# GpSimd makes three of the eight candidate levels of the first feed-forward

## The diff under test

GpSimd writes levels 3, 4 and 5 as 16-bit halves, ScalarE 6 and 7, VectorE 0, 1 and 2. The selection of a piece and the next low bits additionally wait for GpSimd's writes.

```diff
-ACT_CAND = 3
+POOL_CAND, ACT_CAND = 3, 2
...
-        FIRST = LUT // 2 - ACT_CAND
+        FIRST = LUT // 2 - ACT_CAND - POOL_CAND
...
         @block.gpsimd
...
+            def side_levels(p):
+                u, w = p % 2, width(p)
+                buffer_free(pool, p)
+                pool.wait_ge(bit_done, p + 1)
+                for j in range(FIRST, FIRST + POOL_CAND):
+                    words = lev[u][:, j, 0:w].bitcast(U16)
+                    for h in range(2):
+                        pool.tensor_scalar(words[:, h::2], m0[u][:, 0:w], less[:, j, h:h + 1], half_of[:, j, 0, h:h + 1],
+                                           ALU.mult, ALU.add).then_inc(side_done, 1)
+
+            pool.wait_ge(tab_done, 3)
+            side_levels(0)
             pool.wait_ge(stats, 2 * TT + 1)
             pool.tensor_tensor(rstd[:, :], ve[:, :], half[:, :], ALU.pow).then_inc(rstd_done, 1)
+            for p in range(1, PIECES):
+                side_levels(p)
...
             def candidates(p):
...
-                for j in range(FIRST, LUT // 2):
+                for j in range(FIRST + POOL_CAND, LUT // 2):
...
             def bit0(p):
...
                     dve.wait_ge(cand_done, 2 * ACT_CAND * (p - 1))
+                    dve.wait_ge(side_done, 2 * POOL_CAND * (p - 1))
...
             def select(p):
...
                 dve.wait_ge(cand_done, 2 * ACT_CAND * (p + 1))
+                dve.wait_ge(side_done, 2 * POOL_CAND * (p + 1))
```

More of the change, by code:

```diff
@@ L157, in quantised_ffn @@
         bit_done = s_.sem("bit_done")
-        upper_done, mask_done, cand_done = s_.sem("upper_done"), s_.sem("mask_done"), s_.sem("cand_done")
+        upper_done, mask_done, cand_done, side_done = (s_.sem(n) for n in ("upper_done", "mask_done", "cand_done", "side_done"))
         look = s_.sem("look")
```

## The program it belongs to

```python
def _L0_ffn_ref(x, lut, gate_idx, up_idx, down_idx):      # x (4, 512, 512), INTER 1376, LUT_SIZE 16
    def _ghost_linear(x, idx, lut):
        w = lut[idx]
        return jnp.einsum('bsh,oh->bso', x, w)
    gate = _ghost_linear(x, gate_idx, lut)
    up = _ghost_linear(x, up_idx, lut)
    h = jax.nn.silu(gate) * up
    return _ghost_linear(h, down_idx, lut)

x = x + 0.5 * ffn(layernorm(x))
x = x + attention(layernorm(x))
x = x + 0.5 * ffn(layernorm(x))
```

## The kernel as it stood

| | |
|---|---|
| median of 3 runs | 1242.33 us (1241.41 to 1258.18) |
| the profiled execution: its time | 1249.32 us |
| its span on the slowest core, core 1 | 1247.6 us |
| spans of the 8 cores | 1215.1 to 1247.6 us |
| end of the first feed-forward on core 1 | about 251.5 us |
| from 80 to 120 us: busy PE, DVE, ACT, POOL | 27.80, 39.33, 38.47, 0.00 us |
| granted TensorE clock from 80 to 120 us | 0.74 |

### One profiled run, no edit

One profiled execution on the slowest core, in us unless ns is written; L12 is line 12 of the kernel. 1 busy time (PEld: TensorE's weight loads), 2 busy tenths in 40 slices (PEclk: granted clock), 3 DMA queues, 4 the chain that ended last, 5 costly groups with the idle time before them and its releaser, 6 DMA issues. The chain is left out here.

```text
span 1247.6 us, 15776 instructions; the slowest of 8 cores (1215.1 to 1247.6 us)
## 1 busy us (share of the span) xinstructions
PE 987.9 (79%) x4311; PEld 616.3 (49%) x4311; DVE 900.9 (72%) x2347; ACT 603.6 (48%) x1547; POOL 611.7 (49%) x708
## 2 busy tenths in 40 slices
PE   1677667769999991688789888788888788759998
PEld 1222223248888880254455455455545444416484
DVE  5999989867888883387676776578878986874210
ACT  6999998546656550544444444234433442303010
POOL 0000000045555532777777666789999989631000
PEclk9877777789999996689897898677877985858999
DMA  3421221122955829334442556326353534109300
GB/s 84 167 86 68 72 89 59 42 68 88 259 165 182 225 73 241 96 100 126 141 141 91 136 144 203 122 92 210 125 188 119 203 128 152 68 1 359 134 1 17
DMA packets 117320, 157.92 MB, mean 127 GB/s; under 512 B 5760, under 2 KB 96992, under 8 KB 111856
## 3 DMA queue, kind: packets, MB, share of 16 engines
q1 hardware_dynamic: 115216, 138.55, 35.4%
q10 hardware_dynamic: 2016, 18.35, 4.5%
HBM read 129.97 MB, written 26.92 MB: 126 GB/s over the span
## 5 line engine op out<-in xcount | busy, mean ns | idle before, releaser
L1245 ACT ACTIVATE sc_X<-sc_pX,sc_mask 64x16 f32<-64x16 f32 (+4 forms) x768 | 138.6, 274 | 108.2 <-PE sc_pC L1141 104.8
L1177 PE MATMUL sc_pW<-sc_busy 128*128 128x512 bf16 x498 | 168.3, 469 | 24.0 <-DVE sc_KN L1425 24.0
L529 POOL TENSOR_TENSOR pr_wl<-ab_w,pr_wh 128x512 fp32r<-128x512 f32 x80 | 103.3, 1302 | 96.4 <-ACT pr_wh L601 96.4
L306 ACT ACTIVATE f_lev<-f_m,f_half_of,f_less 128x1024 uint16<-128x1024 int32 (+2 forms) x102 | 137.4, 1456 | 12.7 <-PE f_po L266 6.8
L257 PE MATMUL f_pgu<-f_xnT,f_lev 128*128 128x512 f32 (+1 forms) x176 | 101.6, 743 | 48.0 <-DVE f_lev L363 48.0
L1315 DVE TENSOR_TENSOR sc_pC<-sc_zt,sc_pC 128x128 f32<-128x128 f32 (+5 forms) x126 | 51.6, 409 | 115.4 <-PE sc_pC L1141 83.0
L706 DVE SCALAR_TENSOR_TENSOR pr_y<-pr_pp,pr_cw,pr_y 128x511 f32<-128x511 f32 (+1 forms) x144 | 95.0, 660 | 31.0 <-ACT pr_y L628 27.6
L513 POOL MEMSET pr_half<- 128x4 f32 x1 | 0.1, 101 | 234.5 <-POOLq L119 234.5
L576 PE MATMUL pr_pp<-pr_xh,pr_wl 128*128 128x512 f32 (+2 forms) x320 | 114.2, 357 | 0.0
L576 PE MATMUL pr_pp<-pr_xh,pr_wh 128*128 128x512 f32 (+2 forms) x320 | 111.1, 347 | 0.0
L576 PE MATMUL pr_pp<-pr_xl,pr_wh 128*128 128x512 f32 (+2 forms) x320 | 111.0, 347 | 0.0
(11 more groups left out here) (196 smaller groups left out, 2433.7 us busy)
## 6 DMA issues: line engine op xcount, KB each, us to landing
sc_Gr<-gk_d SPq DMA_DIRECT2D x64, 448.0 KB, 7.2
ab_w<-in_W ACTq DMA_DIRECT2D x14, 1280.0 KB, 6.1
sc_Gq<-gq_d SPq DMA_DIRECT2D x8, 2048.0 KB, 7.6
sc_Ab<-al_d SPq DMA_DIRECT2D x14, 1024.0 KB, 8.2
sc_b<-b_d SPq DMA_DIRECT2D x16, 512.0 KB, 5.7
f_idx<-in_idx SPq DMA_DIRECT2D x15, 512.0 KB, 4.2
ou_gu<-gu_d SPq DMA_DIRECT2D x1, 5504.0 KB, 38.5
gu_d<-f_lev SPq DMA_DIRECT2D x10, 512.0 KB, 2.9
```

The costliest lines, as they stand in the source:

```text
L306: act.activation(words[:, h::2], m0[u][:, 0:w], ACT.Identity, bias=half_of[:, j, 0, h:h + 1], scale=less[:, j, h:h + 1]).then_inc(cand_don ...
L529: pool.tensor_tensor(wl[h % 2][:, i, :, :], w[h % 2][:, i, :, :], wh[h % 2][:, i, :, :].bitcast(F32), ALU.subtract)\
L1177: pe.matmul(pW[:, :], busy[:, 0:P], busy[:, :], start=True, stop=True)
L1245: ins = act.activation(dst[..., n, :], src[..., n, :], ACT.Copy, scale=mask_[:, n:n + 1])
```

## Timing with the edit

Run time went up by 1.4%.

The changed kernel took 1260.48 us (median of 4 runs, 1254.67 to 1264.43) against 1242.5 us before: ratio 1.0144, 95% interval 1.0094 to 1.0194. It is slower by about 18 us.

What follows compares the result with a forecast made beforehand. The first feed-forward's two-piece loop through TensorE, GpSimd, VectorE's turns and selection was taken as the bound: 1.1 us more on some 15 pieces, 17 us, less a microsecond or two at the start, giving 1258 us, between 1232 and 1300.

Steps and rivals of the forecast that it cites:

- The loop: First feed-forward, two pieces per buffer use: 9.8 + 7.8 + 2.9 + 8.75 = 29.3 us, 14.6 a piece, 1.1 more than before.
- two terms in it: Between TensorE's last read and the selection: GpSimd's six operations, 7.8 us, and VectorE's level writes and low bits, 2.9 us.
- the start: At the start of the first feed-forward: a microsecond or two taken off the 17 us loss.
- Turns: First feed-forward: VectorE's three level writes and low bits take turns with GpSimd, adding 2.9 us to the two-piece loop.
- The price of one operation: GpSimd's one-input operation of 1024 elements in the first feed-forward: estimated 1.3 us, 7.8 us for six.
- The count of pieces: First feed-forward of 17 pieces: the extra 1.1 us charged over some 15 of them, 17 us.
- The strongest way to the other side: First feed-forward: engines overlap freely, GpSimd needs 1.0 us an operation; loop 24.6 us, kernel near 1224 us; no separate chance.

## Review

### Why the prediction was right on the time, and where it was not

The direction came out as forecast, and the time within 3 us, 1258 for 1260.5. The loop was right where it was worked out; two terms in it were off and cancelled, it was counted for too many pieces, and the start went the other way. That the time came so near is in part luck.

**The main cause: the work was moved to an engine that needs as long for it, at the same place of the same loop, and that disturbs VectorE.** The forecast said that the loop runs from TensorE's last read through the candidates and the selection back to TensorE, and that GpSimd would replace ScalarE in it with no gain. It does: before, a piece took 13.56 us from TensorE's second to its tenth start (mean of the eight cores), and 14.57 after. ScalarE's six activations took 8.4 us, GpSimd's six operations take 8.7 undisturbed and 9.6 to 10.6 beside VectorE's writes. Leaving out half of the operations brought the block from 254.2 to 228.5 us, below the 243.3 of the kernel before; cutting VectorE's level writes to 8 of their 1024 columns instead brought it only to 242.1, with VectorE waiting 38.5 us for GpSimd. The length of GpSimd's work in the loop thus sets a floor, which lies where the kernel was before, and is why nothing was gained. The 10.9 us that were lost are 3.5 at the start and 7.4 behind it. The 7.4 go with the turns: from GpSimd's start to the selection it is 10.7 us in the loop, and 9.3 with VectorE's writes cut to 8 columns. No run takes the turns away altogether, so that their share is read from the traces and not measured by itself.

**Turns.** The forecast let VectorE's writes and GpSimd take turns, from four normalisations that took 1.91 us with GpSimd idle and 3.03 with it at work. For writes of this kind the runs bear that out more strongly: with GpSimd's first power moved ahead of its level operations, so that it was busy all the while, each normalisation took 1702 ns instead of 540. Over 13 pieces three level writes took 51.9 us where five had taken 48.1, so VectorE gained nothing from being relieved. The Trainium skill, "SBUF — State Buffer", section "SBUF: two separate sides", says that VectorE in a two-port mode and GpSimd hold a shared pair of ports as an exclusive lock for a whole instruction. The trace agrees for the normalisations and level writes, where those that met GpSimd lost about 1.0 to 1.2 us each, and for the predicated copies, which take their masks from PSUM and lost nothing (4752 ns before, 4708 after). The forecast also let the low bits take turns, and there it was wrong: they go from SBUF to SBUF as well and kept their 0.68 us beside GpSimd. Why they are spared stays open.

**The price of one operation** was put at 1.3 us. It was 1.45 us undisturbed (three in 4.34 us, in the run that left only three a piece). The Trainium skill, "GPSIMD Engine Reference", section "Engine selection", calls one-input work on GpSimd roughly line-rate against VectorE; here VectorE writes a level of 1024 words in 0.74 us, GpSimd half a level of as many elements in 1.45, and the measurement decides.

**The loop** was put at 29.3 us for two pieces: 9.8 of TensorE, 7.8 of GpSimd, 2.9 of VectorE's level writes and low bits in turn with it, 8.75 of selection. From TensorE's second to its tenth start it was 29.1 (mean of the eight cores). The two terms in the middle were put at 10.7 together and were 10.7 from 131.46 to 142.13 us, but GpSimd's own part is 8.7 of it and the turns 2.0: one was too small and the other too large, and that they cancel is chance.

**The count of pieces** missed. 1.1 us was charged to each of some 15 pieces, 17 us; the rest of the block behind TensorE's first piece became 7.4 us longer. The eight gaps just named hold 8.1 us of it. The last four gaps, of the down weights, took 14.0 us before already and 14.4 after, 1.4 us in all. The other gaps and the end became 2.1 us shorter, most of it in the first gap (12.8 to 11.4 us), where GpSimd does not yet stand between TensorE and a selection.

**The start** is the step that failed outright. A microsecond or two was to be won there, as ScalarE has less to do for the first piece. Instead TensorE's first piece came 3.5 us later behind the first low bits (28.5 for 25.0 us). GpSimd's six operations, 10.1 us, stood in front of the power that the normalisation needs. With the power put ahead of them TensorE's first piece still came at 28.8 us: the normalisations were then held up instead, 6.59 us for 1.91.

**The rest.** Loop and start make 10.9 us, where the forecast had 15 to 16; the mean of the eight spans rose by 10.6. The measured 18 us is the difference of medians of the slowest core. In a larger set of runs, the kernel before had a median of 1247.6 us, 5 more than the one compared with, so that the difference is 13 us by that set. The agreement between 1258 and 1260.5 is thus closer than the terms are, and some us of it are chance. The projections were 3.1 us longer in the profiled execution (233.3 for 230.2), and took 231.0 to 233.0 us in the four variants of the changed kernel; there is one profiled execution of the kernel before, and whether this belongs to the change stays open.

The strongest way to the other side, GpSimd at 1.0 us an operation and without turns, did not come: both of its conditions failed.

### What to carry to other kernels

Moving work to an idle engine shortens a loop only if the work leaves the loop or gets shorter in it; look where the receiving engine must start and who waits for its end, not at its idle share. Work given to GpSimd is also paid for by VectorE: count about 1 us of waiting (here 1.0 to 1.2) for each write like these levels or normalisations that meets it, and place the two so that they do not meet (here, beside predicated copies); which operations are spared, as the low bits were, has to be read from a trace. How much is moved decides: with six operations a piece the block lost 11 us, with four, VectorE writing one level more, it gained nothing, and with three, which leaves half of each of the three levels unwritten, no selection waited for GpSimd and the block was 14.8 us shorter than before.

### What was not expected of the hardware

- A GpSimd multiply-add from int32 to every second 16-bit word took 1.45 us for 1024 elements and 0.91 us at the shortest for 512: by an estimate from the two about 0.37 us fixed and 1.05 ns an element. ScalarE does the same operation in about 1.4 us, so that GpSimd was hardly slower than it.
- The turns look like whole instructions: four VectorE operations of 540 ns became 1702 ns each, within 15 ns of one another (1701 to 1716), beside GpSimd operations of about 1.5 us (12 in 18.53 us).
- Two alternating buffers with a contended engine did not settle into an even beat: on the slowest core the gate and up pieces came in pairs, 16.5 to 17.7 us and about 11.9. Its down pieces came evenly again, 13.9 to 14.9 us.
- VectorE's low bits, a shift from SBUF to SBUF of 1024 words, took 0.68 us beside a busy GpSimd as without it, while level writes of as many words grew from 0.74 to 1.7 or 1.8.
- TensorE's 16 matmuls of a piece took 7.13 us in some pieces, at a granted clock of 1.00 (2.4 GHz), and 8.8 to 10.0 in others of the same kernel, at 0.81 to 0.71 on average, so in part at the lower level. The short ones followed idle times of about 1 to 3 us, but so did some long ones (8.83 us behind 1.86 us of idle), so the idle time alone does not tell which it will be.
